# Where the gathered expert sum joins the residual: a VectorE add instead of a ScalarE scaling and an identity product

### Which function is being tuned?

```python
xn = _layernorm(x)
# state-space block
z, xBC, dt = split(xn @ in_proj_w)
xBC = silu(causal_conv4(xBC));  x_part, B, C = split(xBC)
state = state * exp(A * dt) + (x_part * dt) outer B      # per token
y = state . C + x_part * D
g = y * silu(z)
g = g * rsqrt(mean(g ** 2) + EPS) * norm_w
ssm = g @ out_proj_w
# experts
w, sel = top_k(xn @ gate_w.T, 2);  w = softmax(w)
ffn = sum over the two of  w * (xn @ expert_w[sel])
out = x + ssm + ffn
```

### Which lines change?

`unscaled` and the identity product go, and with them the root that only they used. `finish` is split: `residual` still multiplies the PSUM tile by the inverse root and adds into the residual tile `XC`, early in the iteration two after the chunk, and frees `PZ` by a new event `o_ev`; `expert_sum` adds `U` to `XC` at the end of the same iteration and raises `fin`, on which the output store and the reuse of `U` now wait. For the last chunk the sum comes ahead of the residual. GpSimd issues its gathers one chunk less ahead, and the second first-gather ahead of the first add. The declarations are left out below.

```diff
@@ GpSimd
                 if c >= NXC:
-                    e.wait_ge(u_ev, c - NXC + 1)
+                    e.wait_ge(fin, c - NXC + 1)
                 e.indirect_dma_start(
                     out=U[b][:], out_offset=None, in_=ysd,
...
             fetch_first(0)
+            fetch_first(1)
             add_second(0)
-            fetch_first(1)
-            add_second(1)
-            fetch_first(2)
             for c in range(NCH):
                 e.wait_ge(ssq, c + 1)
-                e.tensor_scalar(ROOT[:, c:c + 1], SS[:, c:c + 1], EPS, None,
+                e.tensor_scalar(RMS[:, c:c + 1], SS[:, c:c + 1], EPS, None,
                                 ALU.add).then_inc(ms_eps, 1)
                 e.wait_ge(ms_eps, c + 1)
-                e.tensor_tensor(RMS[:, c:c + 1], ROOT[:, c:c + 1], MHALF[:],
+                e.tensor_tensor(RMS[:, c:c + 1], RMS[:, c:c + 1], MHALF[:],
                                 ALU.pow).then_inc(rms, 1)
-                e.tensor_tensor(ROOT[:, c:c + 1], ROOT[:, c:c + 1], HALF[:],
-                                ALU.pow).then_inc(iroot, 1)
-                if c + 3 < NCH:
-                    fetch_first(c + 3)
                 if c + 2 < NCH:
-                    add_second(c + 2)
+                    fetch_first(c + 2)
+                if c + 1 < NCH:
+                    add_second(c + 1)
@@ TensorE, out_proj
                 else:
-                    e.wait_ge(fin, c)
+                    e.wait_ge(o_ev, c)
...
                 for k, j in order:
                     if k % 8 == 0 and j == 0:
                         e.wait_ge(yt_ev, 2 * c + k // 8 + 1)
-                    e.matmul(PZ[:, j * 512:(j + 1) * 512],
-                             GTT[c % 2][:, k * 128:(k + 1) * 128],
-                             WOUT[:, k * D + j * 512:k * D + (j + 1) * 512],
-                             start=(k == 0), stop=False)
+                    li = e.matmul(PZ[:, j * 512:(j + 1) * 512],
+                                  GTT[c % 2][:, k * 128:(k + 1) * 128],
+                                  WOUT[:, k * D + j * 512:
+                                       k * D + (j + 1) * 512],
+                                  start=(k == 0), stop=(k == 15))
                     if c == NCH - 1 and k == 15:
-                        e.wait_ge(u_ev, c + 1)
-                        e.matmul(PZ[:, j * 512:(j + 1) * 512], ident,
-                                 UR[c % 2][:, j * 512:(j + 1) * 512],
-                                 start=False, stop=True).then_inc(o_mm, 1)
+                        li.then_inc(o_mm, 1)
                 if c < NCH - 1:
-                    e.wait_ge(u_ev, c + 1)
-                    for j in range(2):
-                        li = e.matmul(PZ[:, j * 512:(j + 1) * 512], ident,
-                                      UR[c % 2][:, j * 512:(j + 1) * 512],
-                                      start=False, stop=True)
                     li.then_inc(o_mm, 1)
@@ ScalarE
-            def unscaled(c):
-                b = c % NXC
-                e.wait_ge(iroot, c + 1)
-                e.wait_ge(y2_add[b], 16 * (c // NXC + 1))
-                if c >= 2:
-                    e.wait_ge(o_mm, c - 1)
-                e.activation(UR[c % 2][:], U[b][:], AF.Identity,
-                             scale=ROOT[:, c:c + 1]).then_inc(u_ev, 1)
...
                     yt_out(c - 1, 1)
-                    unscaled(c - 1)
                 if c < NCH:
                     square(c)
@@ VectorE
-            def finish(c):
+            def residual(c):
                 b = c % NXC
                 e.wait_ge(rms, c + 1)
                 e.wait_ge(xc_ld[b], 16 * (c // NXC + 1))
-                for j in range(2 if c == NCH - 1 else 1):
+                e.wait_ge(o_mm, c + 1)
+                e.scalar_tensor_tensor(XC[b][:], PZ[:], RMS[:, c:c + 1],
+                                       XC[b][:], ALU.mult, ALU.add
+                                       ).then_inc(o_ev, 1)
+
+            def expert_sum(c):
+                b = c % NXC
+                e.wait_ge(xc_ld[b], 16 * (c // NXC + 1))
+                e.wait_ge(y2_add[b], 16 * (c // NXC + 1))
+                e.drain()
+                e.tensor_tensor(XC[b][:], U[b][:], XC[b][:], ALU.add
+                                ).then_inc(u_sum if c == NCH - 1 else fin, 1)
+
+            def last_residual():
+                c = NCH - 1
+                b = c % NXC
+                e.wait_ge(rms, c + 1)
+                e.drain()
+                for j in range(2):
                     sl = slice(j * 512, j * 512 + 512)
-                    if c < NCH - 1:
-                        sl = slice(0, D)
-                    e.wait_ge(o_mm, c + 1 + j)
+                    e.wait_ge(o_mm, NCH + j)
                     e.scalar_tensor_tensor(XC[b][:, sl], PZ[:, sl],
                                            RMS[:, c:c + 1], XC[b][:, sl],
                                            ALU.mult, ALU.add
...
             for c in range(NCH + 2):
                 if c < NCH - 1:
                     state_new(c, 0)
-                if c >= 2:
-                    finish(c - 2)
+                if 2 <= c <= NCH:
+                    residual(c - 2)
...
                 if c + 1 < NCH:
                     skip_x(c + 1)
+                if 2 <= c <= NCH:
+                    expert_sum(c - 2)
+                if c == NCH:
+                    expert_sum(NCH - 1)
+                if c == NCH + 1:
+                    last_residual()
```

More of the change, by code:

```diff
@@ L196, in build_nc @@
         y2_add = [sem("y2_add%d" % i) for i in range(NXC)]
-        iroot = sem("iroot")
-        u_ev = sem("u_ev")
+        o_ev = sem("o_ev")
+        u_sum = sem("u_sum")
         dtx = sem("dtx")
@@ L249, in build_nc @@
         o += 64
-        ROOT = at("ROOT", NCH, F32, o)
-        o += 64
         BST = at("BST", 12, F32, o)
@@ L262, in build_nc @@
         MHALF = at("MHALF", 1, F32, o)
-        HALF = at("HALF", 1, F32, o + 32)
         o += 64
@@ L383, in build_nc @@
         U = rooms("U", NXC, D, BF16)
-        UR = rooms("UR", 2, D, BF16)
         S = rooms("S", 2, DI, BF16)
@@ L651, in prog_gpsimd @@
             e.memset(MHALF[:], -0.5).then_inc(mhalf, 1)
-            e.memset(HALF[:], 0.5).then_inc(mhalf, 1)
-            e.wait_ge(mhalf, 2)
+            e.wait_ge(mhalf, 1)
             for c in range(8):
```

### What did one profiled run look like?

How to read it: one execution, slowest core, us unless ns; L and a number is a source line. 1 busy time by engine, 2 the same in 40 slices (tenths; PEclk the granted TensorE clock), 3 DMA queues, 4 the chain that set the end, 5 groups by cost and what they waited for, 6 DMA issues and landing times.

```text
span 684.5 us, 11282 instructions; the slowest of 8 cores (668.6 to 684.5 us)
## 1 busy us (share of the span) xinstructions
PE 610.1 (89%) x3406; PEld 298.7 (44%) x3406; DVE 399.3 (58%) x434; ACT 358.2 (52%) x439; POOL 184.0 (27%) x261
## 2 busy tenths in 40 slices
PE   1685589999989799999999999998749999999997
PEld 1442334444434344445555554453324545445443
DVE  2687577699836355541333332336728787878772
ACT  2876588655555556553455422121326565656563
POOL 3788013330311010021222222210143423333310
PEclk9998889999999999999999999999969999999999
DMA  8995999999999955566998758353979999999831
GB/s 209 282 298 139 174 168 163 176 188 180 195 175 191 201 116 111 133 161 131 271 280 252 236 139 184 114 135 102 213 184 195 237 252 230 229 198 253 202 108 63
DMA packets 88488, 127.74 MB, mean 187 GB/s; under 512 B 41776, under 2 KB 50224, under 8 KB 87920
## 3 DMA queue, kind: packets, MB, share of 16 engines
q1 hardware_dynamic: 69200, 82.63, 43.9%
q0 software_dynamic: 19232, 44.39, 40.6%
HBM read 104.27 MB, written 39.58 MB: 210 GB/s over the span
## 4 chain that ended last, share of the span: by engine, by line
PE 63%; DMA 17%; DVE 7%; SPq 3%; issue 3%; DVEq 2%; ACT 2%; POOL 1%; ACTq 0%; POOLq 0%
PE PA L913 18%; PE PZ L1010 15%; PE PZ L803 9%; PE PA L786 8%; DMA szd<-ZST 7%; DVE ACC L1235 4%; DMA XR<-x 4%; DMA sxd<-SXF 3%; DMA U<-ysd,PU 3%; PE PT L893 2%; PE PA L972 2%; PE PA L978 2%; PE PT L991 2%; PE PA L948 2%; PE PA L953 2%
## 5 line engine op out<-in xcount | busy, mean ns | idle before, releaser
L1235 DVE SCALAR_TENSOR_TENSOR ACC<-XB,CF,ACC 128x1024 f32<-128x1024 bf16 x108 | 139.4, 1292 | 82.2 <-ACT ACC L1076 76.3
L913 PE MATMUL PA<-WE,XTT 128*128 x624 | 142.6, 382 | 2.5 <-DVE YST L1445 2.3
L786 PE MATMUL PA<-XN,WT 128*128 128x512 bf16 x576 | 135.1, 389 | 0.0
L803 PE MATMUL PZ<-WZ,XN 128*128 128x512 bf16 x512 | 118.7, 385 | 8.2 <-ACT ZST L1093 8.2
L1445 DVE TENSOR_SCALAR YST<-PA,WSL 128x1024 bf16<-128x1024 f32 x39 | 50.0, 1283 | 115.6 <-PE PA L913 76.6
L1010 PE MATMUL PZ<-WOUT,GTT 128*128 128x512 bf16 x512 | 113.3, 379 | 0.9 <-ACT GTT L1186 0.9
L913 PEld LDWEIGHTS PA<-WE,XTT 128*128 128x128 bf16 x624 | 59.9, 98 | 68.7 <-issue 5.1
L786 PEld LDWEIGHTS PA<-XN,WT 128*128 128x128 bf16 x576 | 56.8, 100 | 69.1 <-issue 7.6
L803 PEld LDWEIGHTS PZ<-WZ,XN 128*128 128x128 bf16 x512 | 50.2, 99 | 71.6 <-issue 14.4
L1163 ACT COPY XTT<-PT 128x1024 bf16<-128x1024 bf16 x39 | 39.4, 1010 | 75.2 <-PE PT L893 75.1
L1010 PEld LDWEIGHTS PZ<-WOUT,GTT 128*128 128x128 bf16 x512 | 49.9, 98 | 61.4 <-issue 1.9
(11 more groups left out here) (147 smaller groups left out, 611.0 us busy)
## 6 DMA issues: line engine op xcount, KB each, us to landing
WE<-we POOLq DMA_DIRECT2D x64, 256.0 KB
ysd<-YST SPq DMA_DIRECT2D x39, 256.0 KB
XR<-x SPq DMA_DIRECT2D x16, 512.0 KB, 17.9
sxd<-SXF SPq DMA_DIRECT2D x32, 256.0 KB, 8.9
szd<-ZST SPq DMA_DIRECT2D x64, 128.0 KB, 9.2
WOS<-wo SPq DMA_DIRECT2D x16, 512.0 KB
SZ<-szd SPq DMA_DIRECT2D x16, 512.0 KB
XC<-x SPq DMA_DIRECT2D x16, 512.0 KB, 8.0
```

Of the source, the lines that this page charges most:

```text
L786: li = e.matmul(PA[:, (n % 2) * 1024 + j * 512: (n % 2) * 1024 + (j + 1) * 512], WT[b][:, k * 128:(k + 1) * 128], XN[:, k * L + half * D + ...
L803: li = e.matmul(PZ[:, (u % 2) * 512:(u % 2 + 1) * 512], XN[:, k * L + c * 128:k * L + (c + 1) * 128], WZ[blk % 2][:, k * 512:(k + 1) * 512 ...
L913: li = e.matmul(PA[:, (s % 2) * 1024 + j * 512: (s % 2) * 1024 + (j + 1) * 512], XTT[s % 2][:, k * 128:(k + 1) * 128], WE[k][:, bass.ds(fi ...
L1235: li = e.scalar_tensor_tensor(ACC[b][:], XB[b][:, 4 - t:1028 - t], CF[:, C_CW + ft * 4 + t:C_CW + ft * 4 + t + 1], ACC[b][:], ALU.mult, AL ...
```

### How long did it take before?

| what | value |
|---|---|
| time, median of 3 | 692.83 us (690.85 to 710.63) |
| the profiled execution's own time | 686.31 us |
| its span, slowest core (core 7) | 684.5 us |
| spans of the eight cores | 668.6 to 684.5 us |
| mean granted TensorE clock, core 7 | 0.968 |
| TensorE busy | 610.1 us (89%) |
| VectorE busy | 399.3 us (58%) |
| ScalarE busy | 358.2 us (52%) |
| GpSimd busy | 184.0 us (27%) |
| HBM traffic over the span | 210 GB/s |

### What happened to the run time?

New time over old: 0.9739, so faster.

The kernel after the change takes 672.76 us against 689.63 us for the kernel before, medians of ten runs each. Without the executions in the slow state (710.63 us before; 687.48 and 764.65 us after) the means are 689.78 us and 671.81 us, 18.0 us apart, and their ratio is 0.9739, with a 95% interval of 0.9714 to 0.9765. The three runs of the first table had put the kernel before at 692.83 us; the larger set is used from here on.

What follows compares the result with a forecast made beforehand. TensorE was taken to bound the last stage, with a period of about 11.7 us. Savings of 14.7 us at its start and 4 us in later chunks were summed to about 18 us: 692.8 - 18 = 675 us, range 667 to 685 us.

Steps and rivals of the forecast that it cites:

- The stall: Start of the last stage: TensorE's first identity product waits 11.6 us for ScalarE's scaled sum; removing this saves 14.7 us.
- The identity product: TensorE's chain in the last stage: dropping the product saves 0.43 us in each of 14 later chunks, 6.0 us at most.
- VectorE as the new limit: Later chunks: VectorE's add, about 1.2 us, and drain fill its 1.5 us idle, leaving 0.3 us gain a chunk, 4 us.
- The strongest rival: VectorE becomes the bound in the last stage: 14 us go back, about 692 us; no chance of its own given.
- its first condition: For VectorE to become the bound: its waits inside an iteration of the last stage stay; no separate size given.
- the second: For VectorE to become the bound: the add costs a full 1 us more per period of the last stage.
- loads only where the output store now holds them back: Last stage: later store release delays the next transposed load by most of an iteration, bearable as issued two iterations ahead.

### Why was the prediction right, and which step it left out?

The forecast was 675 us from 692.8 us, a gain of 18 us. Measured were medians of 672.76 us and 689.63 us, and a gain of 18.0 us by the means (ratio 0.9739). The main cause of the gain is the removed stall of TensorE at the start of the last stage: 14.8 us of the 18.4 us by which that stage became shorter. Before, TensorE's first identity product had waited 11.6 us for the scaled expert sum, because GpSimd could compute the root for the scaling only after a gather ahead of it in its queue had landed. That the two numbers agree to a tenth is partly luck: the forecast's terms were 14.7 us and 4 us, which is 18.7 us and not 18, and a load that it left out took some of the gain back.

- The stall, forecast at 14.7 us. The starts of the first two output products moved from 26.05 us apart to 11.25 us (medians of eight cores): 14.8 us. Adding the first matmuls at half clock to the 11.6 us wait was needed; the wait alone would have been 3 us short.

- What removes it. The forecast named both the later use of the sum and GpSimd's new order without parting them. With GpSimd's new order alone, in the old kernel, the gain was 9.8 us, and the first identity product still waited 6.8 us on the slowest core, now for the second gather itself. With the sum on VectorE alone and the old order the gain was 10.7 us, and on the slowest core TensorE waited 12.5 us for the first residual, which needed the inverse root that stood behind a gather. The gains' intervals (7.5 to 12.0 us and 6.2 to 15.3 us) are too wide to tell whether the halves overlap, but the traces show what each leaves: the first two products start 17.3 us apart with the order alone, 15.65 us with the sum alone (medians) and 11.25 us on every core with both. Both belong to the cause.

- The identity product, forecast at 0.43 us in each chunk. With the products alone left out the period, from one output product to the next, fell from 11.69 us to 11.25 us and the kernel gained 7.2 us, with the stall still there (TensorE waited 7.3 to 14.3 us). The work saved on TensorE is the lesser part.

- VectorE as the new limit, forecast to leave TensorE 0.3 us of the 0.43 us per chunk, 4 us in all. The period after the change is 11.42 us at the median, 0.27 us below the 11.69 us of before; with the last chunks 2.7 + 1.6 = 4.3 us. That the add is what holds the rest was tested: cut to 32 of 1,024 columns, the period is 11.25 us on all cores and the kernel is 4.4 us faster still (2.7 us of it in the last stage, at the median). The add took 1.22 us where about 1.2 us had been taken from a product of the same width. The size was not derived, though: 10.2 us of VectorE's iteration and 1.3 us for add and drain make 11.5 us, 0.2 us a chunk. The period came out at 11.33 us where VectorE's wait for ScalarE's eviction was 0.37 us, and at about 11.6 us where it was 0.65 us, so 0.3 us was a fair guess at a mean.

- The strongest rival, that VectorE's inner waits would stay and 14 us go back, did not come about, though its first condition largely did: the wait for ScalarE's eviction, 0.3 to 0.5 us in most iterations before, was 0.37 to 0.67 us after the change (both on core 4, the slowest after it). What failed was the second, that the add would cost 1 us more per period: each iteration had begun with 1.5 us in which VectorE waited for TensorE, and the add fitted into them. Nor did the add wait for the gathered rows on any core.

- The step that was left out. The forecast looked at loads only where the output store now holds them back, and those made nobody wait. But a transposed load that was issued before any output store came late on three cores. On core 4 of the kernel before it was issued at 482.3 us and first used at 517.2 us, as TensorE stood still in between; after the change it was issued at 482.8 us and wanted at 504.7 us. It landed 24.6 us after its issue, VectorE waited 3.1 us for it, and the second and third output products started 14.5 us apart, against 11.3 to 11.7 us on the cores without such a wait; two other cores show 0.9 and 2.1 us of the same wait. The sum held since this lies in one chunk, but it hit the core that was slowest in the profiled execution. GpSimd's new order may have a part in it: on that core six gathers had been issued by 497 us, where the kernel before had issued three. No run here changed the loads, so what delayed this one is not shown.

### What carries over to other kernels?

An operand that comes late by a gather should be joined where there is slack, and not in the bounding engine's accumulation group; whatever a compute queue issues ahead of a small result that others need should not itself wait for a transfer. Undoing each half by itself tells whether a stall has one cause or two: here each half alone gave about half of the gain. When a stall is taken away, ask which transfers had finished under its cover, and when work is moved into another engine's idle time, measure that idle time per period against the period that is to come, not against the old one.

### What did the runs show of the hardware?

Landing times in the crowded start of the stage were long. On core 4 after the change the packets between 494 us and 504 us took 1.31 times the time that 16 DMA engines have in that stretch (the profile's DMA share) and yet moved 88 GB/s; in the same stretch of the kernel before the share was 1.12, at 219 GB/s. A 512 KB transposed load issued at 482.75 us landed 24.6 us later; its issue held SyncE's queue for 11.1 us of them. The 256 KB gathers of that core whose landing the trace shows landed 6.7 to 17.7 us after issue over the whole stage, median 8.8 us.

The Trainium skill, page "DMA: Bandwidth & Descriptors", section "Latency and other measured facts", gives 261 GB/s for a DMA transpose with a non-contiguous middle dimension; at that rate 512 KB would take an estimated 2.0 us. The same page of the Trainium skill, section "Anatomy of one DMA — SWDGE (gpsimd) path", fits one DMA issued from GpSimd with a fixed 2.0 us plus the bytes at 436 GB/s, an estimated 2.6 us for a 256 KB gather. The traces differ, 24.6 us for the load above and 8.8 us for the gathers' median, and here they decide: in this stage, with gathers and loads in flight together, these are not the times to plan with.
